# A graph attention layer on one core: lane numbers in PSUM, half rows added by TensorE

## The chip, the cores and the metric

The kernel runs on one core of one Trainium2 chip. The metric is device time in microseconds (us): the time of one execution of the program on that core. A core has five engines that run their own instruction streams and meet at semaphores: TensorE (PE in the rows, its weight loads PEld), VectorE (DVE), ScalarE (ACT), GpSimd (POOL) and SyncE (SP), which here issues DMAs.

## What is computed

The reference is one layer of graph attention over 6250 nodes and 100000 edges with 128 features and 8 heads, cut here to what the change concerns.

```python
ni, nj = node_features[src], node_features[dst]          # h = relu(layernorm(x)), gathered
hidden = ni @ ni_w.T + ni_b + (nj @ nj_w.T + nj_b) + (edge_features @ e_w.T + e_b)
hidden = where(hidden >= 0, hidden, 0.2 * hidden)        # the leak
attn_logits = einsum('ehd,hd->eh', hidden.reshape(E, 8, 16), attn_proj)
ex = exp(attn_logits - segment_max(attn_logits, src)[src])
messages = (concat([nj, edge_features]) @ msg_w.T + msg_b) * (ex / segment_sum(ex, src)[src])
agg = segment_sum(messages, src)                         # by source node
out = x + agg @ out_w.T + out_b
```

## The kernel before

The kernel first makes node tables, sorts the edges by source node into a table of rows in DRAM (`sorted_rows`), and then walks over these rows twice. A sorted row holds the half row (the destination's and the edge's part of `hidden`, 128 numbers), the source node's number, and the message. Nodes lie in buckets of 128. The two walks are the stages `logits` and `sums`, and only they are touched by the change. Between them stands a short stage that looks at the spread of the logits, behind them the output stage.

Both walks take the rows in groups of 512 (J = 4 tiles of 128 rows), 224 groups in all. W = 8 groups make a round with buffers of their own; there are 28 rounds. The first two rounds are written out, the other 26 run as a loop over a register. Each engine runs its own list of steps with lags, built by `staggered`: in its step s an engine handles group s in a step of lag 0, group s-2 in one of lag 2, and so on. That list alone sets the order on an engine; semaphores set the rest. The groups are called even and odd below by their place u in the round.

In `logits`, step by step: GpSimd takes the node number less the bucket's base (`rel_bf`, L1144, lag 0); TensorE spreads it over the partitions (`spread`, L1088, lag 0, four matmuls); ScalarE makes the distance to the lane number (`away`, L1120, lag 0) and out of it a transposed one-hot (`one_t`, L1126, lag 1); TensorE multiplies the one-hot by three bf16 parts of the node table (`hidden`, L1106, lag 2, twelve matmuls into bank 4 + u % 4 of PSUM). For even groups TensorE also adds the half row by a matmul with the identity (L1109, four per group), and ScalarE copies the sum out of PSUM into `hid` (L1134, lag 3). For odd groups VectorE adds the half row while it evicts (`add_half`, L1167, lag 3). Then VectorE leaks in place (`leak`, L1174, lag 4), GpSimd multiplies by the attention weights (`scale`, L1154, lag 5), and VectorE sums over the heads (`head_sums`, L1179, lag 6). Before every second `hidden` TensorE's sequencer loads four bucket numbers into registers (`OfUnits.of_group`, L1025).

In `sums`: SyncE and ScalarE issue loads of the messages; ScalarE takes the exponential (`exp`, L1426, lag 3); GpSimd weighs the message with it (`weigh`, L1447); VectorE makes the one-hot of a group by comparing the node numbers `t.rel` with the lane numbers 0 to 127 (`one_hot`, L1478, lag 0); TensorE multiplies (`per_node`, L1462, eight matmul records of fp32); VectorE adds the two results of 128 x 136 to the node's accumulators (`add`, L1490, lag 2). It needs a register load too for every second group (L1025). `exp` of a group waits until TensorE is done with the group four before it, because the weighted message `wm` has four buffers.

The order of waits that matters is this part of `hidden`:

```python
pe.wait_ge(one_t_ready[u], i + 1)
wait_back(pe, evicted, i, u, 4)
buckets_now = bucket_of.of_group(i, u)
```

Of the kernel before, what the change touches and what calls it, by code (L numbers as in the profile page):

```python
# [1040 lines left out]
def logits(nc, pl, t):  # L1041
# [3 lines left out]
    with ExitStack() as ctx:  # L1045
# [19 lines left out]
        a_parts = (high_part(t.node_a[:, :]), high_part(t.node_a_rest), low_half(t.node_a_rest))  # L1065

        def on_tensor(u):
            return u % 2 == 0

        with nc.Block() as block:  # L1070
            @block.sync
# [11 lines left out]
            def _(pe):  # L1083
# [11 lines left out]
                def hidden(i, u):  # L1095

                    pe.wait_ge(one_t_ready[u], i + 1)
                    wait_back(pe, evicted, i, u, 4)
                    buckets_now = bucket_of.of_group(i, u)
                    for j in range(J):  # L1100
                        b = buckets_now[j // K]
                        to = hid_ps[u][:, j * D:(j + 1) * D]
                        parts = (a_parts[0][:, ds(b * D, D)], a_parts[1][:, ds(b * D, D)],
                                 a_parts[2][:, ds(b * D, D)])
                        for k, part in enumerate(parts):
                            last = nc.tensor.matmul(to, one_t[:, u, j * P:(j + 1) * P], part,  # L1106
                                                    start=k == 0, stop=k == 2 and not on_tensor(u))
                        if on_tensor(u):
                            last = nc.tensor.matmul(to, t.ident[:, :], half[:, u, j * H2:j * H2 + D],  # L1109
                                                    start=False, stop=True)  # L1110
                    last.then_inc(summed[u], 1)
# [47 lines left out]
            def _(dve):  # L1159
# [11 lines left out]

                def leak(i, u):
                    dve.wait_ge(evicted[u], i + 1)
                    v.scalar_tensor_tensor(hid[:, u, :], hid[:, u, :], SLOPE, hid[:, u, :],  # L1174
                                           ALU.mult, ALU.max).then_inc(leaky[u], 1)

                def head_sums(i, u):
# [209 lines left out]
def sums(nc, pl, t):  # L1387
# [3 lines left out]
    with ExitStack() as ctx:  # L1391
# [6 lines left out]
        def sems(name):  # L1398
# [5 lines left out]
        loaded, one_ready, exp_ready, wm_ready, tile_summed = map(  # L1404
            sems, ("msg_loaded", "one_s_ready", "exp_ready", "wm_ready", "tile_summed"))
        added = sem("added")

        sum_ps = [t.psum[:, u, 0:Q * WM] for u in range(W)]

        with nc.Block() as block:  # L1410
            @block.sync
# [10 lines left out]
            @block.scalar  # L1422
            def _(act):
                def exp(i, u):
                    wait_back(act, tile_summed, i, u, 4)
                    nc.scalar.activation(  # L1426
                        wm[:, u % 4, :].rearrange("p (j f) -> p j f", j=J)[:, :, D:WM],
                        t.logits[:, ds((i * W + u) * J * H, J * H)].rearrange("p (j h) -> p j h", j=J),
                        ACT.Exp, bias=t.less_top[:, :]).then_inc(exp_ready[u], 1)

                rows_of = OfUnits(nc, act, "row_a", t.unit_row, pl.E)

                def load(i, u):

                    starts = rows_of.of_group(i, u)
                    wait_used(act, wm_ready[u], i)
                    load_units(t, act, starts, range(1, Q, 2), u, msg, H2, D, loaded)

                staggered(act, N_IT, [(0, load), (3, exp)], W)
# [31 lines left out]
            def _(dve):  # L1471
                v = nc.vector

                v.memset(t.nodes_flat[:, :], 0.0).then_inc(added, Q * (W - 1))

                def one_hot(i, u):
                    wait_used(dve, tile_summed[u], i)
                    v.tensor_tensor(one[:, u, :].rearrange("p (j n) -> p j n", j=J),  # L1478
                                    over(t.rel[:, ds((i * W + u) * J, J)], P),
                                    under(t.lane[:, :], J), ALU.is_equal).then_inc(one_ready[u], 1)  # L1480

                bucket_of = OfUnits(nc, dve, "bucket_s", t.unit_bucket, pl.NT - 1)

                def add(i, u):
                    dve.wait_ge(tile_summed[u], i + 1)
                    for q, b in enumerate(bucket_of.of_group(i, u)):
                        unit = (i * W + u) * Q + q
                        acc = t.nodes_flat[:, ds(b * WM, WM)]
                        dve.wait_ge(added, unit + Q * (W - 1))
                        v.tensor_tensor(acc, acc, sum_ps[u][:, q * WM:(q + 1) * WM],  # L1490
                                        ALU.add).then_inc(added, 1)

# [144 lines left out]
```

## Time and profile before

| | |
|---|---|
| time, median of 3 runs | 2274.91 us (2274.56 to 2275.15) |
| the profiled execution's own time | 2272.36 us |
| its span in the trace | 2270.5 us |
| mean granted TensorE clock | 0.949 of full speed |
| busy share of the span: PE, DVE, POOL, ACT | 72%, 67%, 63%, 37% |
| `logits`, first spread to last head sum | 1253.8 to 1747.4 us |
| `sums`, first one-hot to last add | 1776.8 to 2168.6 us |

The times of the stages are counted from the start of the span. Busy shares are means over stages with different limits, so the rows further down are taken from the two stages alone. In a timeline row the first number is the start, the second the duration; what stands in square brackets is the idle time ahead of the instruction and what ended it. Matmul ends are modelled, so TensorE's pace is read from the starts of its weight loads (PEld).

### The profile page before, as it was taken

What the parts mean: (1) busy time and instruction counts of PE and PEld (TensorE: products, weight loads), DVE (VectorE), ACT (ScalarE), POOL (GpSimd) and SP (SyncE); (2) the same over time, 40 slices, a digit from 0 to 9 for tenths busy, and PEclk for the clock granted to TensorE, in tenths of its full rate; (3) what the DMA queues carried; (4) which work ended last, traced back from release to release, by engine and by line L of the source; (5) the groups of instructions that cost most, each with busy time, mean ns of one, the idle gap of its engine ahead of it and who ended that gap; (6) DMA issues with size and microseconds to landing.
All of it is one profiled execution on the core that took longest, in us unless ns stands there. A gap on an engine that the chain in (4) does not pass through costs nothing. (4 is left out here: it accounts for less than half of the span.)

```text
span 2270.5 us, 54349 instructions
## 1 busy us (share of the span) xinstructions
PE 1641.8 (72%) x14443; PEld 1312.6 (58%) x14444; DVE 1531.3 (67%) x3410; ACT 841.1 (37%) x1476; POOL 1439.7 (63%) x1698
## 2 busy tenths in 40 slices
PE   0553988888888888888884677777775566666678
PEld 0222766666666666666663666666664455555555
DVE  3984655555555555555552688888889888888842
ACT  0101443433344444433332566666664111111111
POOL 0001777777777777777776688888885765555500
PEclk9986999999999999999997899999998899999965
DMA  3212655555555555555552555555552655555521
GB/s 89 69 46 60 192 177 181 176 181 181 179 181 180 179 176 184 176 180 178 181 179 103 135 124 126 125 125 126 126 125 57 153 152 147 147 148 148 141 68 45
DMA packets 358180, 320.56 MB, mean 141 GB/s; under 512 B 35946, under 2 KB 304556, under 8 KB 358146
## 3 DMA queue, kind: packets, MB, share of 16 engines
q1 hardware_dynamic: 258290, 184.34, 30.9%
q0 software_dynamic: 37632, 105.65, 12.8%
q10 hardware_dynamic: 62224, 30.16, 5.2%
q8 instruction: 15, 0.25, 0.1%
q14 instruction: 19, 0.16, 0.0%
HBM read 204.39 MB, written 116.00 MB: 141 GB/s over the span
## 5 line engine op out<-in xcount | busy, mean ns | idle before, releaser
L824 POOL DMA_INDIRECT sorted_rows<-rows,place x784 | 783.8, 1000 | 248.8 <-issue 185.0
L929 PE MATMUL psum<-w_edge,feat_t 128*128 128x256 f32 x1568 | 477.4, 386 | 0.0
L874 ACT COPY rows<-psum 128x1024 f32<-128x1024 f32 x196 | 198.4, 1012 | 570.9 <-DMA sorted_rows<-rows,place 345.1
L935 PE MATMUL psum<-windows,dst_hot_t 128*128 128x256 bf16 x2352 | 395.3, 276 | 0.0
L1462 PE MATMUL psum<-wm,one_s 128*128 128x136 f32 x1792 | 267.2, 292 | 134.3 <-DVE one_s L1478 121.3
L1447 POOL TENSOR_TENSOR wm<-msg,wm 128x512 f32<-128x512 f32 x224 | 251.5, 1128 | 164.5 <-ACT wm L1426 164.5
L1154 POOL TENSOR_TENSOR hid<-hid,attn 128x512 f32<-128x512 f32 x224 | 284.5, 1270 | 90.3 <-DVE hid L1174 90.3
L1462 PEld LDWEIGHTS psum<-wm,one_s 128*128 128x128 f32 x1792 | 223.7, 191 | 177.7 <-issue 171.9
L935 PEld LDWEIGHTS psum<-windows,dst_hot_t 128*128 128x128 bf16 x2352 | 227.0, 97 | 127.8 <-issue 0.3
L990 DVE TENSOR_TENSOR place<-place_f,pad_off 128x4 int32<-128x4 f32 x196 | 33.0, 168 | 396.8 <-DMA sorted_rows<-rows,place 396.4
L1106 PE MATMUL psum<-node_a,one_t 128*128 x896 | 182.6, 221 | 123.6 <-ACT one_t L1126 123.5
L1174 DVE SCALAR_TENSOR_TENSOR hid<-hid 128x512 f32<-128x512 f32 x224 | 231.8, 1035 | 44.6 <-ACT hid L1134 44.6
L1478 DVE TENSOR_TENSOR one_s<-rel,lane 128x512 f32<-128x512 f32 x224 | 248.2, 1109 | 8.4 <-issue 8.4
L929 PEld LDWEIGHTS psum<-w_edge,feat_t 128*128 128x128 f32 x1568 | 236.4, 188 | 10.8
L1120 ACT ACTIVATE away<-psum,less_p 128x512 bf16<-128x512 f32 x224 | 155.0, 692 | 183.0 <-PE psum L1088 183.0
L1106 PE MATMUL psum<-nodes,one_t 128*128 x1792 | 220.2, 219 | 0.0
L1109 PE MATMUL psum<-half,ident 128*128 128x128 f32 x896 | 196.8, 301 | 0.0
L899 PE MATMUL psum<-ident_bf,dst_hot 128*128 128x128 bf16 x784 | 78.1, 222 | 155.4 <-DVE dst_hot L956 155.3
L1426 ACT ACTIVATE wm<-shared,less_top 128x32 f32 (+1 forms) x224 | 71.9, 321 | 314.6 <-PE psum L1462 313.6
L1106 PEld LDWEIGHTS psum<-node_a,one_t 128*128 128x128 bf16 x896 | 87.8, 98 | 142.6 <-issue 142.6
L1126 ACT ACTIVATE one_t<-away,ones 128x512 bf16<-128x512 bf16 x224 | 160.8, 718 | 0.0
L899 PEld LDWEIGHTS psum<-ident_bf,dst_hot 128*128 128x128 bf16 x784 | 45.3, 98 | 199.4 <-DVE dst_hot L956 199.1
(167 smaller groups left out, 2822.7 us busy)
## 6 DMA issues: line engine op xcount, KB each, us to landing
half<-sorted_rows SPq DMA_DIRECT2D x448, 132.0 KB, 2.6
feat<-in_edge_attr SPq DMA_DIRECT2D x195, 256.0 KB
msg<-sorted_rows ACTq DMA_DIRECT2D x224, 128.0 KB, 2.5
msg<-sorted_rows SPq DMA_DIRECT2D x224, 128.0 KB, 2.6
windows<-dst_table SPq DMA_DIRECT2D x196, 128.0 KB, 2.1
sorted_rows<-rows,place POOLq DMA_INDIRECT x784
dst_table<-bm_out SPq DMA_DIRECT2D x50, 128.0 KB, 1.7
out<-xs SPq DMA_DIRECT2D x4, 640.0 KB
```

The source lines that it names most:

```text
L824: nc.gpsimd.indirect_dma_start(out=t.rows[:, :], out_offset=bass.IndirectOffsetOnAxis(ap=place[:, u, j:j + 1], axis=0), in_=rows[:, u, j * ...
L874: nc.scalar.copy(rows_view(u), prod_view(u)).then_inc(rows_ready[u], 1)
L929: last = nc.tensor.matmul(to, feat_t[:, u % 2, j * P:(j + 1) * P], t.w_edge[:, :], start=True, stop=not near)
L935: last = nc.tensor.matmul(to, dst_hot_t[:, u % 2, j * P:(j + 1) * P], part, start=False, stop=k == 2)
L1106: last = nc.tensor.matmul(to, one_t[:, u, j * P:(j + 1) * P], part, start=k == 0, stop=k == 2 and not on_tensor(u))
L1109: last = nc.tensor.matmul(to, t.ident[:, :], half[:, u, j * H2:j * H2 + D], start=False, stop=True)
L1126: nc.scalar.activation(one_t[:, u, :], away[:, u % 2, :], ACT.Relu, bias=t.ones[:, 0:1], scale=-1.0).then_inc(one_t_ready[u], 1)
L1154: nc.gpsimd.tensor_tensor(h, h, under(t.attn[:, :], J), ALU.mult).then_inc(scaled[u], 1)
L1174: v.scalar_tensor_tensor(hid[:, u, :], hid[:, u, :], SLOPE, hid[:, u, :], ALU.mult, ALU.max).then_inc(leaky[u], 1)
L1447: nc.gpsimd.tensor_tensor(tiles[:, :, 0:D].rearrange("p j (h d) -> p j h d", d=HD), msg[:, u, :].rearrange("p (j h d) -> p j h d", j=J, d=HD),
L1462: last = nc.tensor.matmul(sum_ps[u][:, (j // K) * WM:(j // K + 1) * WM], one[:, u, j * P:(j + 1) * P], wm[:, u % 4, j * WM:(j + 1) * WM], ...
L1478: v.tensor_tensor(one[:, u, :].rearrange("p (j n) -> p j n", j=J), over(t.rel[:, ds((i * W + u) * J, J)], P), under(t.lane[:, :], J), ALU. ...
```

## The change

Three things are changed. In `sums` the lane numbers are copied once into PSUM bank 4, and the one-hot reads them there; the matmuls' results use four banks in place of eight, and the counter `added` starts accordingly, so that TensorE may be four groups ahead of the adds where it was eight. VectorE waits for that copy before it clears the accumulators. In `logits` every group now has its half row added by TensorE and is copied out by ScalarE (`on_tensor` is true for all u), so `add_half` does nothing. And `leak` takes its first operand from the bank in PSUM and its second from the copy in SBUF, for which `hidden` waits until the leak of the group four before it has been done, where it waited for the eviction of that group.

```diff
--- before.py
+++ after.py
@@ -1065,7 +1065,7 @@
         a_parts = (high_part(t.node_a[:, :]), high_part(t.node_a_rest), low_half(t.node_a_rest))
 
         def on_tensor(u):
-            return u % 2 == 0
+            return u >= 0
 
         with nc.Block() as block:
             @block.sync
@@ -1095,7 +1095,7 @@
                 def hidden(i, u):
 
                     pe.wait_ge(one_t_ready[u], i + 1)
-                    wait_back(pe, evicted, i, u, 4)
+                    wait_back(pe, leaky if on_tensor(u) else evicted, i, u, 4)
                     buckets_now = bucket_of.of_group(i, u)
                     for j in range(J):
                         b = buckets_now[j // K]
@@ -1171,7 +1171,8 @@
 
                 def leak(i, u):
                     dve.wait_ge(evicted[u], i + 1)
-                    v.scalar_tensor_tensor(hid[:, u, :], hid[:, u, :], SLOPE, hid[:, u, :],
+                    v.scalar_tensor_tensor(hid[:, u, :], hid_ps[u] if on_tensor(u) else hid[:, u, :],
+                                           SLOPE, hid[:, u, :],
                                            ALU.mult, ALU.max).then_inc(leaky[u], 1)
 
                 def head_sums(i, u):
@@ -1404,8 +1405,11 @@
         loaded, one_ready, exp_ready, wm_ready, tile_summed = map(
             sems, ("msg_loaded", "one_s_ready", "exp_ready", "wm_ready", "tile_summed"))
         added = sem("added")
-
-        sum_ps = [t.psum[:, u, 0:Q * WM] for u in range(W)]
+        lane_ready = sem("lane_ready")
+        BANKS = 4
+        lane_ps = t.psum[:, BANKS, 0:P]
+
+        sum_ps = [t.psum[:, u % BANKS, 0:Q * WM] for u in range(W)]
 
         with nc.Block() as block:
             @block.sync
@@ -1428,6 +1432,7 @@
                         t.logits[:, ds((i * W + u) * J * H, J * H)].rearrange("p (j h) -> p j h", j=J),
                         ACT.Exp, bias=t.less_top[:, :]).then_inc(exp_ready[u], 1)
 
+                nc.scalar.copy(lane_ps, t.lane[:, :]).then_inc(lane_ready, 1)
                 rows_of = OfUnits(nc, act, "row_a", t.unit_row, pl.E)
 
                 def load(i, u):
@@ -1471,13 +1476,14 @@
             def _(dve):
                 v = nc.vector
 
-                v.memset(t.nodes_flat[:, :], 0.0).then_inc(added, Q * (W - 1))
+                dve.wait_ge(lane_ready, 1)
+                v.memset(t.nodes_flat[:, :], 0.0).then_inc(added, Q * (BANKS - 1))
 
                 def one_hot(i, u):
                     wait_used(dve, tile_summed[u], i)
                     v.tensor_tensor(one[:, u, :].rearrange("p (j n) -> p j n", j=J),
                                     over(t.rel[:, ds((i * W + u) * J, J)], P),
-                                    under(t.lane[:, :], J), ALU.is_equal).then_inc(one_ready[u], 1)
+                                    under(lane_ps, J), ALU.is_equal).then_inc(one_ready[u], 1)
 
                 bucket_of = OfUnits(nc, dve, "bucket_s", t.unit_bucket, pl.NT - 1)
 
@@ -1486,7 +1492,7 @@
                     for q, b in enumerate(bucket_of.of_group(i, u)):
                         unit = (i * W + u) * Q + q
                         acc = t.nodes_flat[:, ds(b * WM, WM)]
-                        dve.wait_ge(added, unit + Q * (W - 1))
+                        dve.wait_ge(added, unit + Q * (BANKS - 1))
                         v.tensor_tensor(acc, acc, sum_ps[u][:, q * WM:(q + 1) * WM],
                                         ALU.add).then_inc(added, 1)
 
```

The same on TensorE, in the first round of `logits`, for an odd group (`spread` and half of its `hidden`): `one_t` is the one-hot, `node_a` and `nodes` are the parts of the node table, `ISA` and `REGISTER_ALU` rows compute addresses. Before:

```order
L1088 MATMUL psum<-ident_bf,rel_bf 128x128 x4
L1027 ISA
L1106 MATMUL psum<-node_a,one_t 128x128
L1106 REGISTER_ALU
L1106 MATMUL psum<-nodes,one_t 128x128
L1106 ISA
L1106 MATMUL psum<-nodes,one_t 128x128
L1106 MATMUL psum<-node_a,one_t 128x128
L1106 MATMUL psum<-nodes,one_t 128x128 x2
```

And in the changed kernel:

```order
L1088 MATMUL psum<-ident_bf,rel_bf 128x128 x4
L1027 ISA
L1106 MATMUL psum<-node_a,one_t 128x128
L1106 REGISTER_ALU
L1106 MATMUL psum<-nodes,one_t 128x128
L1106 ISA
L1106 MATMUL psum<-nodes,one_t 128x128
L1109 MATMUL psum<-half,ident 128x128
L1106 MATMUL psum<-node_a,one_t 128x128
L1106 MATMUL psum<-nodes,one_t 128x128 x2
L1109 MATMUL psum<-half,ident 128x128
```

Behind each tile's three matmuls now stands the one with the identity, as it did in even groups. On ScalarE, in the first round of `logits`, two steps before the change:

```order
L1120 ACTIVATE away<-psum,less_p 128x512
L1126 ACTIVATE one_t<-away,ones 128x512
L1120 ACTIVATE away<-psum,less_p 128x512
L1126 ACTIVATE one_t<-away,ones 128x512
L1134 COPY hid<-psum 128x512
```

And two steps of the changed kernel:

```order
L1134 COPY hid<-psum 128x512
L1120 ACTIVATE away<-psum,less_p 128x512
L1126 ACTIVATE one_t<-away,ones 128x512
L1134 COPY hid<-psum 128x512
L1120 ACTIVATE away<-psum,less_p 128x512
L1126 ACTIVATE one_t<-away,ones 128x512
```

There is now one copy out of PSUM in each step, not in every second one. On VectorE in the same stage, two steps before:

```order
L1167 TENSOR_TENSOR hid<-psum,half 128x512
L1174 SCALAR_TENSOR_TENSOR hid<-hid 128x512
L1179 TENSOR_REDUCE shared<-hid 128x32
L1174 SCALAR_TENSOR_TENSOR hid<-hid 128x512
L1179 TENSOR_REDUCE shared<-hid 128x32
```

And the same two steps now:

```order
L1174 SCALAR_TENSOR_TENSOR hid<-psum,hid 128x512
L1180 TENSOR_REDUCE shared<-hid 128x32
L1174 SCALAR_TENSOR_TENSOR hid<-psum,hid 128x512
L1180 TENSOR_REDUCE shared<-hid 128x32
```

The add of the half row is gone from the odd step, and the leak reads PSUM and `hid`. At the start of `sums` ScalarE's list begins so:

```order
L1435 COPY psum<-lane 128x128
L1025 TENSOR_LOAD unit_row
L1027 ISA
L1036 DMA msg<-sorted_rows 128x2x128
```

The copy of the lane numbers stands ahead of ScalarE's first load of row numbers and its first DMA.

## Rows read from the trace of the kernel before

**Rows 1.** Busy time by engine in three stretches, its columns named in the first row.

```profile
core 0: us, PE busy (x) PEld busy (x) DVE busy (x) ACT busy (x) POOL busy (x), PEclk, DMA share, GB/s
1253.80:1747.40 493.60, 362.23 (x4480) 332.32 (x4480) 433.06 (x560) 332.87 (x560) 395.88 (x671) 0.99 0.51 122
1771.00:1781.00 10.00, 2.52 (x11) 2.55 (x12) 9.19 (x4) 2.78 (x6) 5.50 (x3) 0.50 0.85 223
1776.80:2168.60 391.80, 267.23 (x1792) 223.74 (x1792) 346.94 (x673) 71.01 (x221) 250.20 (x224) 0.99 0.58 147
```

**Rows 2.** Who waited for whom, logits, 1300 to 1700 us.

```profile
ACT away L1120 <- PE psum L1088: 126.2, 93, 1.4
...
PE psum L1106 <- ACT one_t L1126: 103.2, 92, 1.2
POOL hid L1154 <- DVE hid L1174: 71.8, 92, 0.8
DVE hid L1174 <- ACT hid L1134: 37.2, 92, 0.4
```

**Rows 3.** Timeline of two groups in the logits: PE weight loads and ACT.

```profile
1502.99 0.32 PEld L1088 LDWEIGHTS psum<-ident_bf,rel_bf 128*128 128x128 bf16 x4
...
1503.27 0.10 PEld L1106 LDWEIGHTS psum<-node_a,one_t 128*128 128x128 bf16 x1
...
1503.53 0.69 ACT L1120 ACTIVATE away<-psum,less_p 128x512 bf16<-128x512 f32 x1 [1.35 <-PE psum L1088]
...
1503.95 0.26 PEld L1088 LDWEIGHTS psum<-ident_bf,rel_bf 128*128 128x128 bf16 x4
...
1504.11 0.71 ACT L1126 ACTIVATE one_t<-away,ones 128x512 bf16<-128x512 bf16 x1
...
1504.72 0.57 ACT L1134 COPY hid<-psum 128x512 f32<-128x512 f32 x1
...
1505.50 0.10 PEld L1106 LDWEIGHTS psum<-node_a,one_t 128*128 128x128 bf16 x1 [1.29 <-issue]
...
1507.31 0.32 PEld L1088 LDWEIGHTS psum<-ident_bf,rel_bf 128*128 128x128 bf16 x4
```

**Rows 4.** Three VectorE lines: count, shortest, median and longest duration in ns.

```profile
L1167 DVE TENSOR_TENSOR hid<-psum,half x112: 673/691/693, 1263.1 to 1742.1; 128x512 f32<-128x512 f32 x112
...
L1174 DVE SCALAR_TENSOR_TENSOR hid<-hid x224: 684/734/1391, 1263.8 to 1744.0; 128x512 f32<-128x512 f32 x112
...
L1478 DVE TENSOR_TENSOR one_s<-rel,lane x224: 627/1093/1541, 1776.8 to 2165.1; 128x512 f32<-128x512 f32 x112
```

**Rows 5.** Timeline of VectorE in the sums, around the start of a round.

```profile
1953.43 0.72 DVE L1490 TENSOR_TENSOR nodes<-nodes,psum 128x136 f32 x2
1954.49 0.69 DVE L1478 TENSOR_TENSOR one_s<-rel,lane 128x512 f32<-128x512 f32 x1 [0.34 <-issue]
1955.30 0.30 DVE L1490 TENSOR_TENSOR nodes<-nodes,psum 128x136 f32 x1
...
1955.95 1.09 DVE L1478 TENSOR_TENSOR one_s<-rel,lane 128x512 f32<-128x512 f32 x1
1956.97 0.72 DVE L1490 TENSOR_TENSOR nodes<-nodes,psum 128x136 f32 x2
```

**Rows 6.** Groups of instructions in the sums, 1800 to 2100 us; one issue line.

```profile
L1478 DVE TENSOR_TENSOR one_s<-rel,lane 128x512 f32<-128x512 f32 x172 | 192.5, 1119 | 7.1 <-issue 7.1
L1447 POOL TENSOR_TENSOR wm<-msg,wm 128x512 f32<-128x512 f32 x173 | 190.2, 1103 | 110.5 <-ACT wm L1426 110.5
L1462 PEld LDWEIGHTS psum<-wm,one_s 128*128 128x128 f32 x1365 | 169.4, 189 | 130.8 <-issue 130.4 <-DVE one_s L1478 0.5
...
L1036 ACTq DMA_DIRECT2D msg<-sorted_rows x224: 550/551/742, 1770.2 to 2154.5; - x112
```

**Rows 7.** The register loads of TensorE and VectorE (PEldq, DVEq), in ns.

```profile
L1025 PEldq TENSOR_LOAD <-unit_bucket x112: 329/332/352, 1257.3 to 1738.5; - x112
...
L1025 DVEq TENSOR_LOAD <-unit_bucket x112: 340/353/364, 1780.7 to 2166.3; - x112
```

## Prediction

> **What bounds the kernel now.** I first read the busy times of the stages that the change touches [rows 1]. In `logits` VectorE is busy for 433.06 of 493.60 us, in `sums` for 346.94 of 391.80. From that alone VectorE would bound both. The second view, who waited for whom, says otherwise for `logits` [rows 2]: ScalarE waits for TensorE's spread 93 times, 126.2 us in 400, and TensorE waits for ScalarE's `one_t` 92 times, 103.2 us. These two wait for each other once per pair of groups. GpSimd and VectorE wait too, for the engine ahead of them (71.8 and 37.2 us), so they follow and do not set the pace.
>
> The third view, the timeline of one pair, shows the loop that does [rows 3]. A spread starts at 1502.99; the distance that it feeds at 1503.53 (0.54 later); the one-hot of the even group at 1504.11 (0.58) and ends 0.71 later, at 1504.82; the even group's `hidden` starts at 1505.50. That last gap is 0.68 us, of which 0.33 is TensorE's register load, which stands behind the wait for `one_t` [rows 7]. The even `hidden` with its half rows runs until the next such spread at 1507.31, 1.81 us. The round trip is 0.54 + 0.58 + 0.71 + 0.68 + 1.81 = 4.32 us for two groups. TensorE does the odd group's `hidden` in its shadow, from 1503.27 to 1503.95 (0.68), and then stands idle.
>
> In `sums` the waits point to VectorE: ScalarE waits for TensorE, TensorE for the one-hot, and VectorE lost 7.1 us in 300 [rows 6]. There are 172 one-hots in these 300 us, so a group takes 1.744 us. The one-hot takes 1.119 us on average, but anything between 0.627 and 1.541 [rows 4], though its shape never changes. The leak in `logits` does the same, 0.684 to 1.391. Both read two operands from SBUF while GpSimd works on SBUF. `add_half`, of the same size, reads one operand from PSUM, and in 112 executions it took 0.673 to 0.693, with GpSimd busy for 80% of that stage. So the long ones are waits for GpSimd, and an operand in PSUM takes them away.
>
> **The change, part by part. The one-hot in `sums`.** From the timeline [rows 5]: from the first add of a step to the next one-hot 0.65 us (1955.30 to 1955.95); from the one-hot to the next add its duration less 0.08 (1955.95 to 1956.97 with 1.09). With 0.69, the duration of `add_half`, a step takes 0.65 + 0.61 = 1.26. At the start of a round the branch makes 0.65 into 1.06 (1953.43 to 1954.49), so 0.05 per group more: 1.31. In a step with a register load (every second one) the add can start no sooner than the load and its address instructions allow: 0.81 behind the one-hot at 1954.49, where the one-hot itself had ended after 0.69. If that held in all such steps the mean would be 1.31 + 0.10 = 1.41. At the start of a round the sequencer is late by the branch, so other steps should lose somewhat less. I take 1.38, nearer the upper bound because the load alone is 0.353 [rows 7] and cannot begin before the one-hot is issued. Gain: 224 x (1.744 - 1.38) = 81 us; with the bounds 97 and 75.
>
> Is another engine next? GpSimd's multiply has a mean of 1.103, waits for VectorE's locks included; TensorE's eight weight loads are spaced 169.4 us / 171 groups = 0.99; ScalarE issues one DMA, 0.551 [rows 6], and does one exponential, 71.01 us / 221 = 0.32 [rows 1], 0.87 together. All lie under 1.38. The DMA engines were busy for 0.58 of the stage; at 1.38 that would be 0.58 x 1.749 / 1.38 = 0.74, and at the start of the stage they reached 0.85 and 223 GB/s [rows 1].
>
> **Four banks.** `per_node` of group g now waits for the add of g-4 (it was g-8). That add stands in VectorE's step g-2, ahead of the one-hot of g in step g, for which the same matmul waits anyway. Nothing. If this cover were gone, TensorE's 0.99 would come behind the add.
>
> **The lane copy** stands ahead of ScalarE's first loads, and VectorE's clearing waits for it: at most what a copy four times as wide takes, 0.57 [rows 3]; at least nothing, since VectorE may come later to the stage than ScalarE. I take 0.3.
>
> **`logits`.** The odd groups' add, 112 x 0.691, leaves VectorE, and 112 leaks lose their wait of up to 0.7 us. VectorE did not set the pace, so this is worth nothing as long as the loop of 4.32 stands. Added are four matmuls with the identity in each odd group: an odd `hidden` grows from 0.68 to the even one's 1.81. In the loop TensorE has, per pair, 1.81 + 1.81 and two spreads of 0.28 (1502.99 to 1503.27): 4.18. That fits under 4.32 with 0.14 to spare. The order works out too: with a spread at 0, the odd `hidden` runs from 0.28 to 2.09, the next spread to 2.37, and the even `hidden` can start at 0.54 + 0.58 + 0.71 + 0.68 = 2.51 as before. The register load stays in the loop, as now, within the 0.68. The 112 new copies on ScalarE are 0.57 each; a step of ScalarE becomes 0.58 + 0.61 + at most 0.57 = 1.76 (starts in [rows 3]), under 2.16. They come behind the one-hot in its step, so the loop does not pass through them. `hidden` waits for the leak of the group four before; that leak stands in VectorE's step g and `hidden` in TensorE's step g+2, two steps or 4.3 us of slack. Behind a late `hidden` the spread of the next step would be queued, and ScalarE behind that. The odd loads are released by `summed`, ahead of the old release. At the end of the stage the last odd `hidden` is 1.13 longer and the last leaks are up to 0.7 shorter. I take 0 for the stage; bounds: TensorE alone, 4.18, gives 112 x 0.14 = 16 us back; the load fully exposed, 4.18 + 0.68 = 4.86, costs 112 x 0.54 = 60 us.
>
> **Sum.** The profiled execution took 2272.36, its span 2270.5, the median is 2274.91, 2.55 above it; I take differences and put them on the median: 2274.9 - 81 + 0.3 = 2194 us.
>
> **A rule against PSUM operands.** `add_half` with an operand in PSUM took 0.691, the shortest leak with two in SBUF 0.684 [rows 4]: no price to see there. The Trainium skill, page "VectorE: DVE Perf Modes", section "The TRN2 errata — SBUF-src ops pay a fixed extra latency per instruction", gives 120 cycles of fixed cost for a PSUM source against 58 for SBUF. By that, an estimate from that page, every one-hot would be 65 ns longer, 2194 would become at most 2209, and the two durations above do not bear it out.
>
> **Rivals.**
> - *`logits` gets faster too* (0.06): the loop tightens until TensorE alone sets it: 2194 - 16 = 2178. Against it: the wait for `one_t` and the load behind it are untouched.
> - *TensorE becomes the bound in `logits`* (0.06): the queue runs dry before each even group and the register load comes on top: 2194 + 60 = 2254. For it: only 0.14 us of slack. Against: at 2.51 the even group still starts when `one_t` and the load allow it, 0.14 after the array comes free.
> - *Something else holds `sums`* (0.08): DMA landing late at 0.74 share, or ScalarE's issue work: at 1.5 us per group, 224 x 0.12 more: 2221.
> - *A PSUM operand costs each one-hot a little more* (0.04): the shortest one-hot now took 0.627, `add_half` 0.691, and the 0.064 between them could come on top of my 0.69. Half the steps hide it behind the register load, so 112 to 224 x 0.064: 2201 to 2208. The equal durations of `add_half` and the shortest leak speak against it. The rule above is this case.
> - *GpSimd still blocks the one-hot* (0.02): the broadcast operand `rel` alone suffices; no change in `sums`, 2275.
> - *The other side: the one-hot is slow from PSUM* (0.02), where the same 128 numbers are read four times while TensorE writes other banks. It decides from 1.119 us on, the present mean; at the present longest, 1.541, `sums` takes 224 x 0.42 = 94 us more: 2369. `add_half` at 0.691 speaks against it.
>
> **How the numbers follow.** My forecast, `sums` at 1.38 and `logits` unchanged, has 0.72; its own range is 2184 (1.33 per group) to 2206 (1.41 and a few us in `logits`). The range to 2176 and 2215 takes in the first and fourth rival and the near part of the third, and leaves out about 0.15. A change of 0.2% (4.5 us) is about what a measurement of this kernel can tell from none. Only the fifth case is within that and only the sixth slower: 0.95 faster, 0.02 same, 0.03 slower, the last with a little for what I have not thought of.
>
> **What the new profile would show.** Right: one-hots of 0.68 to 0.70 throughout, 1.36 to 1.41 us per group in `sums`, VectorE still over 85% busy there; leaks of 0.69 throughout; `logits` as long as now, with VectorE near 65% busy and TensorE's wait for `one_t` down from 1.1 us to about 0.1 per pair. Wrong: one-hots that still vary (the lock), one-hots of 0.76 (a price of PSUM), waits of VectorE for TensorE or of GpSimd for DMAs in `sums`, or a pair of groups in `logits` that differs from 4.32 by more than 0.1.

## The result, and the profile after

The changed kernel takes 2184.82 us (median of 4 runs, 2183.12 to 2186.25), the kernel before 2274.73 on the same chip (4 runs, 2273.50 to 2275.15). The ratio is 0.9605, 95% interval 0.9589 to 0.9622: 89.9 us faster. The prediction was 2194, in 2176 to 2215.

The busy times of the same three stretches as in [rows 1], moved to where the stages now lie:

```profile
1253.70:1746.40 492.70, 484.91 (x5376) 450.50 (x5376) 287.59 (x448) 397.46 (x672) 352.86 (x671) 0.99 0.51 122
1771.00:1781.00 10.00, 4.11 (x18) 4.11 (x19) 8.15 (x7) 2.86 (x7) 5.16 (x5) 0.50 0.89 238
1776.20:2080.10 303.90, 267.45 (x1792) 224.17 (x1792) 258.70 (x673) 71.03 (x221) 234.27 (x223) 0.99 0.75 189
```

`logits` is as long as before, 492.7 against 493.6 us, though VectorE is busy there for 287.59 us in place of 433.06 and TensorE for 484.91 in place of 362.23. `sums` went from 391.8 to 303.8, 88 us less. The spans of the two profiled executions differ by 88.0 (2270.5 and 2182.5), so the whole gain lies in `sums`. The granted clock of TensorE stayed at 0.99 of full speed in both stages, its level of 2.4 GHz.

Where it comes from is seen in the duration ranges of the leak and the one-hot, the lines that answer to [rows 4] (shortest, median, longest in ns):

```profile
L1174 DVE SCALAR_TENSOR_TENSOR hid<-psum,hid x224: 681/692/693, 1263.7 to 1743.6; 128x512 f32<-128x512 f32 x112
...
L1484 DVE TENSOR_TENSOR one_s<-rel,psum x224: 628/680/689, 1776.2 to 2076.6; 128x512 f32<-128x512 f32 x112
```

The one-hot had a median of 1093 and a longest of 1541; now none lasts longer than 689 ns. The leak lost its tail of up to 1391 in the same way. Only the first of these was worth something. For the second, the waits in `logits` from 1300 to 1700 us (compare [rows 2]) and the timeline of one pair (compare [rows 3]) tell why:

```profile
DVE hid L1174 <- ACT hid L1134: 162.6, 185, 1.1
POOL hid L1154 <- DVE hid L1174: 108.7, 185, 0.8
ACT away L1120 <- PE psum L1088: 72.3, 185, 0.6
PEld psum L1106 <- issue: 17.3, 92, 0.2
```

```profile
1503.08 0.32 PEld L1088 LDWEIGHTS psum<-ident_bf,rel_bf 128*128 128x128 bf16 x4
...
1503.36 0.10 PEld L1106 LDWEIGHTS psum<-node_a,one_t 128*128 128x128 bf16 x1
...
1503.61 0.69 ACT L1120 ACTIVATE away<-psum,less_p 128x512 bf16<-128x512 f32 x1 [0.54 <-PE psum L1088]
...
1504.20 0.71 ACT L1126 ACTIVATE one_t<-away,ones 128x512 bf16<-128x512 bf16 x1
...
1505.09 0.32 PEld L1088 LDWEIGHTS psum<-ident_bf,rel_bf 128*128 128x128 bf16 x4
...
1505.59 0.10 PEld L1106 LDWEIGHTS psum<-node_a,one_t 128*128 128x128 bf16 x1 [0.18 <-issue]
...
1506.06 0.10 PEld L1106 LDWEIGHTS psum<-node_a,one_t 128*128 128x128 bf16 x1
...
1507.40 0.32 PEld L1088 LDWEIGHTS psum<-ident_bf,rel_bf 128*128 128x128 bf16 x4
```

The loop is the old one: spread 1503.08, distance 0.53 later, one-hot 0.59 later and 0.71 long, 0.68 with the register load until the even `hidden` at 1505.59, 1.81 until the next spread at 1507.40, together 4.32. VectorE now waits 162.6 us for ScalarE's copy, where it waited 37.2: the time taken off it became idle time. TensorE's odd `hidden` fills what had been idle, and its own idle time before the even one is 17.3 us in 92 times, 0.19 per pair, where it had been 1.29 [rows 3].

For `sums`, first the groups of instructions of VectorE and GpSimd (1800 to 2050 us, as [rows 6]), then VectorE's timeline around the start of a round (as [rows 5]):

```profile
L1452 POOL TENSOR_TENSOR wm<-msg,wm 128x512 f32<-128x512 f32 x185 | 194.9, 1058 | 54.8 <-ACT wm L1430 52.0
...
L1484 DVE TENSOR_TENSOR one_s<-rel,psum 128x512 f32<-128x512 f32 x186 | 126.7, 681 | 4.6 <-issue 4.6
```

```profile
1955.25 0.68 DVE L1484 TENSOR_TENSOR one_s<-rel,psum 128x512 f32<-128x512 f32 x1
1955.85 0.72 DVE L1496 TENSOR_TENSOR nodes<-nodes,psum 128x136 f32 x2
1956.49 0.68 DVE L1484 TENSOR_TENSOR one_s<-rel,psum 128x512 f32<-128x512 f32 x1
1957.19 0.74 DVE L1496 TENSOR_TENSOR nodes<-nodes,psum 128x136 f32 x2
1957.84 0.68 DVE L1484 TENSOR_TENSOR one_s<-rel,psum 128x512 f32<-128x512 f32 x1
1958.44 0.73 DVE L1496 TENSOR_TENSOR nodes<-nodes,psum 128x136 f32 x2
1959.36 0.69 DVE L1484 TENSOR_TENSOR one_s<-rel,psum 128x512 f32<-128x512 f32 x1 [0.20 <-issue]
1960.16 0.30 DVE L1496 TENSOR_TENSOR nodes<-nodes,psum 128x136 f32 x1
```

A step takes 1.24 us (1955.25 to 1956.49), with a register load 1.35 (1956.49 to 1957.84); at the start of a round it is 1.52 (1957.84 to 1959.36). VectorE waits for nobody, only 4.6 us in 250 for its own sequencer. GpSimd waits 54.8 us, nearly all of it for ScalarE's exponential: it follows. That leaves three questions: was it GpSimd's multiply that made the one-hot long (the lock of the forecast), what is the other half of the change worth, and what holds `logits` at 4.32.

### The profile page after: what moved, and what is told of

The parts are those of the page before. It is cut to its first block and busy times, and to the rows that moved or that the text cites. A ratio compares the mean times of both kernels' runs of the same rounds, so it can differ in the third digit from the quotient of the medians.

```text
span 2182.5 us, 56169 instructions
## 1 busy us (share of the span) xinstructions
PE 1765.9 (81%) x15339; PEld 1432.2 (66%) x15340; DVE 1297.7 (59%) x3298; ACT 906.2 (42%) x1589; POOL 1381.2 (63%) x1698
## 5 line engine op out<-in xcount | busy, mean ns | idle before, releaser
L1109 PE MATMUL psum<-half,ident 128*128 128x128 f32 x1792 | 392.6, 301 | 0.0
L1452 POOL TENSOR_TENSOR wm<-msg,wm 128x512 f32<-128x512 f32 x224 | 235.9, 1058 | 93.4 <-ACT wm L1430 89.9
L1174 DVE SCALAR_TENSOR_TENSOR hid<-psum,hid 128x512 f32<-128x512 f32 x224 | 155.0, 692 | 235.3 <-ACT hid L1134 235.3
L1109 PEld LDWEIGHTS psum<-half,ident 128*128 128x128 f32 x1792 | 271.0, 191 | 0.0
L1106 PE MATMUL psum<-nodes,one_t 128*128 x1792 | 255.3, 220 | 0.0
L1106 PE MATMUL psum<-node_a,one_t 128*128 x896 | 199.1, 222 | 2.3 <-issue 0.2
L1496 DVE TENSOR_TENSOR nodes<-nodes,psum 128x136 f32 x448 | 131.8, 294 | 40.0 <-PE psum L1467 1.7
```

Of the source, the lines that this page charges most:

```text
L1174: v.scalar_tensor_tensor(hid[:, u, :], hid_ps[u] if on_tensor(u) else hid[:, u, :], SLOPE, hid[:, u, :], ALU.mult, ALU.max).then_inc(leaky ...
L1452: nc.gpsimd.tensor_tensor(tiles[:, :, 0:D].rearrange("p j (h d) -> p j h d", d=HD), msg[:, u, :].rearrange("p (j h d) -> p j h d", j=J, d=HD),
```

## The experiments

Each ratio is to the kernel before on the same chip, with a 95% interval. On the chip of a to d the kernel before took 2278.1 us, on that of e to h 2273.7, on that of k to o 2275.5, so the ratios can be compared across the table and the times only within a chip. Stage lengths and times per group are taken from the trace: `logits` from the first spread to the last head sum, `sums` from the first one-hot to the last add, the time per group as the mean distance of the one-hots from group 17 on, and the one-hot's mean is over all 224. "Branch" is the time from the start of the last add of a round to the start of the first one-hot of the next, across the branch that closes VectorE's loop.

| | us | ratio | `logits`, us | `sums`, us | per group | one-hot, mean | branch |
|---|---|---|---|---|---|---|---|
| before | | 1 | 493.6 | 391.8 | 1.760 | 1.109 | 0.631 |
| after | 2184.82 | 0.9605 | 492.7 | 303.8 | 1.349 | 0.681 | 0.495 |
| a, `logits` undone | 2193.37 | 0.9626 (0.9610 to 0.9642) | 493.3 | 308.1 | 1.366 | 0.681 | 0.631 |
| b, all but the lane | 2217.73 | 0.9735 (0.9719 to 0.9751) | 492.2 | 333.6 | 1.473 | 0.859 | 0.496 |
| c, after, load first | 2153.78 | 0.9456 (0.9441 to 0.9472) | 459.2 | 303.4 | 1.349 | 0.681 | 0.496 |
| d, a with load first | 2151.27 | 0.9441 (0.9425 to 0.9457) | 452.5 | 307.0 | 1.366 | 0.681 | 0.631 |
| e, before, small multiply | 2191.45 | 0.9638 (0.9622 to 0.9655) | 493.5 | 309.2 | 1.368 | 0.692 | 0.631 |
| f, banks and copy | 2274.92 | 1.0004 (0.9995 to 1.0014) | 493.9 | 391.8 | 1.760 | 1.109 | 0.632 |
| g, `logits` part only | 2214.89 | 0.9737 (0.9721 to 0.9753) | 492.8 | 333.6 | 1.473 | 0.860 | 0.495 |
| h, mixed, load first | 2137.99 | 0.9402 (0.9387 to 0.9418) | 441.6 | 308.0 | 1.366 | 0.681 | 0.631 |
| k, g with 19 fillers | 2273.39 | 0.9990 (0.9981 to 1.0000) | 493.4 | 391.8 | 1.760 | 1.109 | 0.631 |
| m, after with 18 fillers | 2190.17 | 0.9624 (0.9607 to 0.9640) | 493.0 | 307.6 | 1.366 | 0.681 | 0.631 |
| n, h with 14 fillers | 2140.58 | 0.9408 (0.9392 to 0.9423) | 441.8 | 310.5 | 1.380 | 0.681 | 0.639 |
| o, h with early fetch | 2122.45 | 0.9330 (0.9314 to 0.9345) | 441.7 | 291.8 | 1.295 | 0.681 | 0.625 |

**a. The sums' part alone.** The part in `logits` is undone:

```diff
-            return u >= 0
+            return u % 2 == 0
...
-                    wait_back(pe, leaky if on_tensor(u) else evicted, i, u, 4)
+                    wait_back(pe, evicted, i, u, 4)
...
-                    v.scalar_tensor_tensor(hid[:, u, :], hid_ps[u] if on_tensor(u) else hid[:, u, :],
-                                           SLOPE, hid[:, u, :],
+                    v.scalar_tensor_tensor(hid[:, u, :], hid[:, u, :], SLOPE, hid[:, u, :],
```

> The changed kernel with its logits part undone: half rows of odd groups added by VectorE again, the leak reads SBUF twice, TensorE waits for the eviction. Theory 1 (the loop of TensorE and ScalarE, 4.32 us per pair of groups, sets the pace of the logits in both kernels, so this part is worth nothing): 2185 us, within 2 us of the changed kernel; a pair in the logits at 4.32 to 4.33; leaks between 0.69 and 1.39 us as before. Rival (the logits part carries the 9 us that the forecast had not counted): about 2194 us.

Measured: the expected 2185 us, within 2 of the changed kernel, were missed. The ratio of 0.9626 would be 2190 us on the chip of the result, where the kernel before takes 2274.7, 5 us more than the whole change. `logits` takes 493.3 us, as with the part; `sums` takes 308.1, 4.3 longer than in the whole change, though not a line of `sums` differs. The one-hots are alike; the branch is 0.631 in place of 0.495, and 0.136 for each of the 25 branches taken are 3.4 us of the 4.3.

**b. All but the lane.** The one-hot reads its lane numbers from SBUF again:

```diff
-                                    under(lane_ps, J), ALU.is_equal).then_inc(one_ready[u], 1)
+                                    under(t.lane[:, :], J), ALU.is_equal).then_inc(one_ready[u], 1)
```

> The changed kernel with all its parts but one: the one-hot of the sums reads the lane numbers in SBUF again (the copy to PSUM and the four banks stay). Theory 1 (the lane operand in PSUM alone makes the gain, by taking VectorE out of GpSimd's way): 2274 to 2277 us, one-hots between 0.63 and 1.54 us again with a mean near 1.1, a group in the sums near 1.75 us. Rival (four banks or the earlier start of the matmuls make part of the gain): under 2270 us.

Measured: 0.9735, not 1. `sums` took 333.6 us with one-hots from 0.629 to 1.539. The theory that nothing but the lane matters misses 58 us here: something else in the change made `sums` faster while the one-hot still read SBUF twice.

**f and g. Which part.** f is the kernel before with the four banks and a lane copy that nobody reads (a's edits and b's). g has only the part in `logits`, with `sums` word for word as before.

> Of the change only the four banks and the copy of the lane numbers (which nothing reads): the one-hot reads SBUF, the logits part is undone. All but the lane had given 2218 where 2275 was expected, with VectorE and GpSimd alternating at 1.47 us per group in place of 1.76. Theory A (that alternation hangs on the logits part, which shortens VectorE's branch at the end of a round of the sums from 0.63 to 0.50 us): here the branch is long, so 1.76 us per group and 2274 to 2280 us. Theory B (four banks or the later start of the accumulators' clearing bring it): 1.47 us and 2218 to 2224 us.

> Of the change only the logits part; the sums are those of the kernel before. Theory A (see the run with four banks and copy): the branch of VectorE at a round's end is 0.50 us, so the sums run at 1.47 us per group and the whole at 2216 to 2220 us. Theory B: the sums at 1.76 and the whole at 2272 to 2278 us. In both the logits take 492 to 494 us, as before, since their loop of 4.32 us is untouched.

Measured: f 1.0004, with `sums` at 391.8 as before, so banks and copy don't speed it up. Ahead of `sums` the copy can be seen in the traces: from the last head sum to the first one-hot lie 29.8 us in f and in the changed kernel, 29.4 before and in g. g 0.9737: the part in `logits` alone speeds up `sums` and leaves `logits` at 492.8. The groups of instructions in g's sums, 1800 to 2050 us:

```profile
L1448 POOL TENSOR_TENSOR wm<-msg,wm 128x512 f32<-128x512 f32 x171 | 252.0, 1510 | 0.0
...
L1479 DVE TENSOR_TENSOR one_s<-rel,lane 128x512 f32<-128x512 f32 x171 | 145.6, 852 | 4.2 <-issue 4.2
```

In the kernel before, one-hots last 1.119 and multiplies 1.103 on average, and GpSimd is idle for 110.5 us [rows 6]. In g the one-hots last 0.852, GpSimd's multiply 1.510, and GpSimd has no idle time. Where the one-hot reads PSUM, the multiply takes 1.058. The same two instructions hinder each other in the kernel before and in g; which of them waits has changed. So with the one-hot in SBUF `sums` has two patterns, a slow one of 1.760 and a quick one of 1.473 us per group.

**k and m. Why the pattern changed.** Taking `add_half` out of the odd steps shortens VectorE's program: its loop of `sums` begins with instruction 780 before (counted in the built program) and 761 in g. k puts 19 instructions back in g, one-column clears of a buffer that is not used any more, ahead of the first step of `logits`, and m puts 18 in the changed kernel; the loop begins at 780 in both.

```diff
+                for k in range(19):
+                    v.memset(t.w_edge[:, k:k + 1], 0.0)
```

> The logits part of the change alone, with 19 one-column clearings of a table that is no longer used put ahead of VectorE's work in the logits, where it waits for its first group anyway. They move VectorE's loop of the sums back to the place in its program that it has in the kernel before (instruction 780, from 761). Theory A (the place of the loop sets the branch, and the branch the alternation with GpSimd): branch 0.63 us, 1.76 us per group in the sums, 2274 to 2280 us. Rival (the faster leaks or the missing adds of the logits have another way into the sums): 1.47 us and 2214 to 2220 us.

> The whole change with 18 such clearings, which puts VectorE's loop of the sums at instruction 780 again. Theory A: the branch at a round's end takes 0.63 in place of 0.50 us, 26 times: 3.5 us more, and since the one-hot no longer meets GpSimd nothing else: 1.366 us per group, 2188 to 2192 us when the kernel before takes 2275 (ratio 0.962 to 0.9635). Rival (place does not matter): 1.349 us, ratio 0.9605.

Measured: k is back at 391.8 us in `sums` and 0.9990; m is at 307.6 and 0.9624, as a. No line of `sums` differs between g and k. The traces of the two part at the first branch taken, ahead of group 24. Up to there the groups 9 to 23 take 1.46 us each in both, and in the kernel before as well. The one-hots and multiplies of VectorE and GpSimd around that branch, first g, then k:

```profile
1812.36 0.90 DVE L1479 TENSOR_TENSOR one_s<-rel,lane 128x512 f32<-128x512 f32 x1
...
1814.12 0.69 DVE L1479 TENSOR_TENSOR one_s<-rel,lane 128x512 f32<-128x512 f32 x1 [0.22 <-issue]
1814.14 1.59 POOL L1448 TENSOR_TENSOR wm<-msg,wm 128x512 f32<-128x512 f32 x1
```

```profile
1813.34 0.90 DVE L1482 TENSOR_TENSOR one_s<-rel,lane 128x512 f32<-128x512 f32 x1
...
1815.12 1.05 POOL L1451 TENSOR_TENSOR wm<-msg,wm 128x512 f32<-128x512 f32 x1
1815.25 1.47 DVE L1482 TENSOR_TENSOR one_s<-rel,lane 128x512 f32<-128x512 f32 x1 [0.36 <-issue]
```

In both, GpSimd's multiply starts 1.78 us behind the one-hot ahead of the branch. VectorE's next one-hot starts 1.76 behind it in g and 1.91 in k. So in g the one-hot comes first and takes 0.69, and the multiply takes 1.59; in k the multiply comes first and takes 1.05, and the one-hot takes 1.47. That the place of the loop in VectorE's program sets the pattern is shown by k. That it does so by the longer branch, which lets GpSimd start first, is read from these rows; no run changed the branch's length at a fixed place.

**e. GpSimd's multiply cut.** The kernel before with the multiply of GpSimd on 128 x 16 numbers in place of 128 x 512. The messages are thus not weighed. Not shown are a clearing of `wm` by GpSimd ahead of the stage and ScalarE's wait for it.

```diff
-                        tiles[:, :, 0:D].rearrange("p j (h d) -> p j h d", d=HD),
-                        msg[:, u, :].rearrange("p (j h d) -> p j h d", j=J, d=HD),
-                        tiles[:, :, D:WM].unsqueeze(3).to_broadcast([P, J, H, HD]),
+                        tiles[:, 0:1, 0:HD], msg[:, u, 0:HD].unsqueeze(1),
+                        tiles[:, 0:1, D:D + 1].to_broadcast([P, 1, HD]),
```

> The kernel before, whose one-hot reads the lane numbers in SBUF, with GpSimd's multiply in the sums cut from 128x512 to 128x16 (the messages are not weighed: that part of the computation is left out). Theory (the long one-hots are waits for GpSimd's multiply): one-hots of 0.68 to 0.72 us, a group in the sums at 1.35 to 1.40 us, 2190 to 2203 us. Rival (they are slowed by the DMA traffic into SBUF, or by the matmuls that read it): one-hots still around 1.1 us, 2275 us or, since DMAs and matmuls come no faster, near that.

Measured, in the groups of instructions of its sums:

```profile
L1482 DVE TENSOR_TENSOR one_s<-rel,lane 128x512 f32<-128x512 f32 x183 | 126.6, 692 | 7.4 <-issue 7.4
...
L1452 POOL TENSOR_TENSOR wm<-msg,wm 128x16 f32<-128x16 f32 x183 | 80.9, 442 | 169.5 <-ACT wm L1429 169.5
```

With both operands in SBUF the one-hot takes 0.692 us, and `sums` 1.368 per group, as a. So it was the multiply that made it long, and being freed of it is worth as much as the lane in PSUM (0.9638 against 0.9626 in a); from PSUM the one-hot is even 0.011 shorter.

**c and d. What holds `logits`.** TensorE's register load is moved ahead of the waits, in the changed kernel (c) and in a (d):

```diff
+                    buckets_now = bucket_of.of_group(i, u)
                     pe.wait_ge(one_t_ready[u], i + 1)
                     wait_back(pe, leaky if on_tensor(u) else evicted, i, u, 4)
-                    buckets_now = bucket_of.of_group(i, u)
```

> The changed kernel with TensorE's register load put ahead of its two waits in the hidden step, so that it no longer stands between ScalarE's one-hot and the even group's first matmul. Theory 1 (the loop of 4.32 us holds the logits, TensorE alone needs 4.18): the loop falls to about 4.32 - 0.5 = 3.8, so TensorE becomes the bound at 4.16 to 4.18; 112 x 0.14 to 0.16 = 16 to 18 us less, 2167 to 2170 us. Rival 1 (TensorE's array is already the bound with 4.32): no change, 2185. Rival 2 (VectorE or GpSimd set the pace): no change either, but then the sums-only kernel with the same edit would not gain.

> The sums part of the change alone, with TensorE's register load put ahead of its waits in the hidden step. Here an odd group costs TensorE only 0.68 us. Theory 1: the loop falls to about 3.8, TensorE needs 3.05 per pair; VectorE, busy 433.06 of 493.60 us with its waits for GpSimd, needs 3.8 to 3.9 and becomes the bound: a pair at 3.85 to 3.95, 112 x 0.37 to 0.47 = 41 to 53 us less than the changed kernel, 2132 to 2144 us. Rival (VectorE was the bound at 4.32, as its busy share suggests): 2180 to 2185 us.

Measured: c's `logits` is 33.5 us shorter than the changed kernel's, d's 40.8 shorter than a's. So the loop with the load behind the wait did set 4.32. Both expectations missed: c gained twice what it should, and d, set against the changed kernel, gains 40.2 in `logits` and loses 3.1 in `sums` with its longer branch, 37 in place of 41 to 53. In c the waits (1300 to 1650 us) have no row of TensorE any more, and TensorE's weight loads follow each other without a gap:

```profile
DVE hid L1174 <- ACT hid L1134: 127.2, 175, 0.9
POOL hid L1154 <- DVE hid L1174: 75.5, 174, 0.6
ACT away L1120 <- PE psum L1088: 41.9, 175, 0.4
```

```profile
1500.44 0.32 PEld L1088 LDWEIGHTS psum<-ident_bf,rel_bf 128*128 128x128 bf16 x4
1500.72 0.10 PEld L1106 LDWEIGHTS psum<-node_a,one_t 128*128 128x128 bf16 x1
...
1501.11 0.10 PEld L1106 LDWEIGHTS psum<-node_a,one_t 128*128 128x128 bf16 x1
...
1502.45 0.32 PEld L1088 LDWEIGHTS psum<-ident_bf,rel_bf 128*128 128x128 bf16 x4
```

A group is 2.01 us, a pair 4.02. That is TensorE alone, which the forecast had put at 4.18; hence 33 us back in place of 16 to 18. The forecast's 4.18 counts twice an even `hidden` of 1.81, read from a row where the load stands ahead of it. Its first tile takes 0.47 there (1505.59 to 1506.06 in the changed kernel), and 0.39 where it follows without a stop (1500.72 to 1501.11); with two of them in a pair, that is the 0.16.

In d, where VectorE still adds the odd half rows, the groups of instructions (1300 to 1650 us) show another bound:

```profile
L1154 POOL TENSOR_TENSOR hid<-hid,attn 128x512 f32<-128x512 f32 x178 | 225.7, 1268 | 0.0
L1174 DVE SCALAR_TENSOR_TENSOR hid<-hid 128x512 f32<-128x512 f32 x177 | 200.9, 1135 | 0.1
```

GpSimd and VectorE are never idle ahead of these, and the leaks are still between 0.683 and 1.467. The pair takes 3.950. So once the load is out of the loop, the change's part in `logits` costs time there: it moves the bound to TensorE, and the stage takes 6.7 us more than in d.

**h. Half of it.** The best of c and d: half rows by TensorE and the leak from PSUM in even groups only.

```diff
-            return u >= 0
+            return u % 2 == 0
```

(on c). 

> The changed kernel with the register load ahead of the waits, and with half rows added by TensorE in even groups alone; there the leak reads PSUM, in odd groups SBUF twice. With the load first, TensorE took 4.02 us per pair when it adds all half rows, and VectorE held a pair at 3.95 when both leaks wait for GpSimd. Theory (in this mix one leak of two is free of GpSimd, so VectorE needs about 3.7 and the loop of TensorE and ScalarE, about 3.8, is the bound): 3.78 to 3.85 us per pair, 11 to 19 us less than the sums-only kernel with the load first, 2132 to 2141 us. Rival (the odd leak's wait for GpSimd still sets the pace): 3.95 us, 2148 to 2152 us.

Measured: 3.853 us per pair, 17.6 us less than c in `logits`. Its longest waits, 1300 to 1650 us, name TensorE and ScalarE once more, once per pair:

```profile
ACT away L1120 <- PE psum L1088: 80.4, 91, 1.0
PEld psum L1106 <- issue: 56.7, 91, 0.7
PE psum L1106 <- ACT one_t L1126: 41.4, 91, 0.5
POOL hid L1154 <- DVE hid L1174: 28.1, 91, 0.4
```

**n. Another place.** The branch was 0.495 where the loop begins at 761 (g) or 762 (b, c, after), and 0.631 at 780 (before, e, k, m) or 781 (a, d, f, h), counted in the built programs. One idea was that the remainder by 16 or 8 decides, another that it is the side of 768. n is h with 14 fillers, so that its loop begins at 795:

> The mixed kernel with the load first and 14 such clearings: VectorE's loop of the sums at instruction 795, from 781. If what counts of the place is its remainder by 16 (or 8), this equals the changed kernel's 763 and the branch takes 0.50 us: 3.5 us less, 2134 to 2136 us. If what counts is on which side of 768 the loop begins, the branch stays at 0.63 and the time at 2138 to 2140 us.

Measured: 0.639, as the second idea has it; and o, below, with its loop at 796, has 0.625. But n tests the first idea less well than its expectation says, for the changed kernel's loop begins at 762 and not at 763: its remainder by 16 is 10, and n's is 11. A border between the remainders 10 and 11 is not excluded, nor one anywhere between 762 and 780: where it lies, and why, stays open. The second add of one step in n also took 0.1 longer than in h, without a cause that I know; `sums` is 2.5 us longer by it.

**o. The register load of `sums` early.** What is left in `sums` is the load in every second step and the branch. In o (on h) the load of the next two groups stands between the two adds of an odd step, into a second set of registers:

```diff
-                bucket_of = OfUnits(nc, dve, "bucket_s", t.unit_bucket, pl.NT - 1)
+                sets = [OfUnits(nc, dve, f"bucket_s{k}_", t.unit_bucket, pl.NT - 1) for k in range(2)]
...
+                        if q == 0 and u % 2 == 1 and not (isinstance(i, int) and i == N_IT - 1 and u == W - 1):
+                            fetch(i, u + 1)
```

> The mixed kernel with the load first, and in the sums VectorE's register load for two groups moved one step ahead, between the two adds of the odd step, with two sets of registers. In the changed kernel a step with the load took 0.69 to 0.79 us from one-hot to add, a step without it 0.598. Theory (the load alone makes that difference, and between the adds it is covered by the wait of the second add for the first): all steps 0.60 to 0.62, 0.06 to 0.07 us less per group, 13 to 15 us less than the mixed kernel, 2122 to 2127 us. Rival (the load only moves and delays the second add, or another engine is next): 2134 to 2140 us.

Measured: every one-hot is followed by the next add after 0.60 us, as VectorE's timeline shows, and `sums` falls to 291.8 us, 1.295 per group:

```profile
1895.80 0.68 DVE L1484 TENSOR_TENSOR one_s<-rel,psum 128x512 f32<-128x512 f32 x1
1896.40 0.73 DVE L1506 TENSOR_TENSOR nodes<-nodes,psum 128x136 f32 x2
1897.04 0.68 DVE L1484 TENSOR_TENSOR one_s<-rel,psum 128x512 f32<-128x512 f32 x1
1897.64 0.73 DVE L1506 TENSOR_TENSOR nodes<-nodes,psum 128x136 f32 x2
```

This is the fastest kernel of the study: 0.9330 of the time before (0.9314 to 0.9345).

## Why the prediction was right, and what was mis-sized

**GpSimd's lock: right.** The leaks fell to 0.681 to 0.693 and no one-hot lasts longer than 0.689, and e shows the other side: without GpSimd's long multiply the SBUF one-hot is short too. The rival that `rel` alone suffices to block it is refuted, since GpSimd was busy for 234.27 of the 303.90 us with no one-hot over 0.689. By the Trainium skill, page "SBUF — State Buffer", section "Who interferes with whom", a VectorE instruction with two inputs in SBUF contends with a GpSimd instruction that reads SBUF, one with at most one such input does not (outside its modes that take both ports), and the order of issue decides who blocks. This case's runs agree: 0.681 against 1.109 on average, and at the first branch of g and k whichever of the two starts first is the short one.

**No price of PSUM: right.** I took 0.69 for the one-hot; it took 0.681, and the leak with one operand in PSUM 0.692. By the table on the page "VectorE: DVE Perf Modes", section "The TRN2 errata — SBUF-src ops pay a fixed extra latency per instruction", the Trainium skill would have it 65 ns longer (an estimate from that page). No run shows that: 0.681 from PSUM stands against 0.692 from SBUF in e, and the measurement decides. The rival with one-hots slow from PSUM falls with it. So does the one by which something else holds `sums`: VectorE waits for nobody there, with the DMA engines at 0.75 of the stage, where I had 0.74.

**The time per group in `sums`: a term mis-sized.** I said 1.38 us, and 1.36 to 1.41 as a sign of being right; it was 1.349, outside. 224 x 0.031 = 6.9 is about what the stage gained beyond the forecast (88 us, 81 forecast). The medians differ by 89.9, 2 us more than the two profiled executions, since the profiled execution of the kernel before lay 2.4 us below its median. By its parts: the plain step is 0.598 + 0.431 + 0.213 = 1.242, where I had 1.26; the register load adds (0.795 + 0.752 + 0.693 + 0.692) / 4 - 0.598 = 0.135 in every second step and 0.01 at the second add, 0.07 per group, as much as I took; the branch adds (0.495 - 0.213) / 8 = 0.035, where I had 0.05. Sum 1.347. The branch's 0.015 was not to be had from the trace of before: it is the 0.631 that became 0.495 because the part in `logits` moved the loop. With the branch of before, as in m, the group takes 1.366.

**`logits` unchanged: right, and by its loop.** The pair is 4.327 in both kernels, and c shows that the load behind the wait held it. TensorE's slack was 0.30 rather than 0.14, since TensorE alone is 4.02. So the gain of the first rival (16 us) was put too low, and the rival that TensorE becomes the bound had even less for it than I said. VectorE is busy for 58% of the stage, where I said near 65%; in `sums` for 85%, as I said.

**Banks and lane copy: right.** f shows no difference in `sums`, and the copy costs 0.4 us between the stages, where I had 0.3.

**What I did not see, and what was chance.** I gave the part in `logits` nothing, and in the whole change it brings the 4.3 us of `sums` that a lacks, most of it by the branch. No step of the forecast led there. Without it, as in a, the time would be 2190 us, nearer the forecast of 2194. Alone the part brings 2.6% (g), by turning `sums` from the slow pattern to the quick one; its effect on the place of a loop in another stage has nothing to do with half rows. The parts don't add up: 3.7% for a and 2.6% for g make 3.95% together, because a takes away the lock that g rearranges.

## What to carry to other kernels

- The one-hot, of fixed shape, varied from 0.63 to 1.54 us because it waited inside its duration. Where you see that, look for the engine that is busy meanwhile and for operands that both fetch from SBUF. Moving one operand to PSUM freed both sides here: 0.681 for the one-hot, 1.058 for the multiply.
- Ask of each engine relieved whether the loop that sets the pace passes through it: here the 112 adds and the long leaks were taken off VectorE without any gain in `logits`, and one register load moved ahead of a wait was worth 33 us.
- Where two engines block each other, the time of an untouched stage can change by 58 us through an edit elsewhere; run a part alone with its program brought back to the old length before crediting it.

## What the runs showed of the hardware that was not expected

- Across the taken branch of a loop of VectorE, 0.495 us lie between the starts of the last add and the next one-hot where the loop begins at instruction 761 or 762 of VectorE's program, and 0.625 to 0.639 where it begins at 780 to 796. In two pairs of kernels (g and k, after and m) the instructions in the loop are the same. What sets the border is open.
- VectorE's one-hot and GpSimd's multiply, which block each other, ran in one of two patterns: multiplies of 1.12 us and one-hots of 1.115 on average (k, 1.760 us per group), or 1.510 and 0.852 (g, 1.473). At the branch where the two kernels part, the one that started first had its short duration (0.69 or 1.05), and the other waited.
- The first tile of TensorE's `hidden` takes 0.39 us behind other matmuls and 0.47 behind a stop for a register load.
